# A turn and one other piece in front of each share of the picks, in a recommendation tower with one-hot lookups

**Profiler page.** One profiled execution on the slowest core, in us unless ns is written; L12 is line 12 of the kernel. 1 busy time (PEld: TensorE's weight loads), 2 busy tenths in 40 slices (PEclk: granted clock), 3 DMA queues, 4 the chain that ended last, 5 costly groups with the idle time before them and its releaser, 6 DMA issues.

```text
span 396.5 us, 13967 instructions
## 1 busy us (share of the span) xinstructions
PE 358.0 (90%) x6221; PEld 324.5 (82%) x6221; DVE 226.0 (57%) x323; ACT 182.1 (46%) x507; POOL 267.2 (67%) x290
## 2 busy tenths in 40 slices
PE   0758879996999999999999999999999899998876
PEld 0657869996899999899889989998889778786876
DVE  3899788895856588346634573556445553112040
ACT  3595463445135362355534553555345626435332
POOL 3777777777777777777777777777777777770000
PEclk9999999998999999999999999999999999999699
DMA  7999753434233233333423133233442221110000
GB/s 195 251 249 253 136 124 93 137 86 113 67 91 91 77 94 78 78 87 91 84 81 89 53 90 81 67 86 86 83 88 57 61 57 55 53 56 15 0 3 2
DMA packets 24475, 36.07 MB, mean 91 GB/s; under 512 B 6909, under 2 KB 18173, under 8 KB 24417
## 3 DMA queue, kind: packets, MB, share of 16 engines
q1 hardware_dynamic: 14930, 15.16, 17.9%
q0 software_dynamic: 9024, 18.50, 17.1%
q10 hardware_dynamic: 462, 1.54, 1.4%
HBM read 35.16 MB, written 0.01 MB: 89 GB/s over the span
## 4 chain that ended last, share of the span: by engine, by line
PE 65%; POOL 20%; issue 8%; DMA 3%; ACT 3%; DVE 1%
POOL rows_in L488 20%; PE pick_ps L527 11%; PE pick_ps L529 10%; PE mlp_ps L594 10%; PE gram_ps L546 9%; PE turn_ps L510 7%; PE mlp_ps L610 6%; PE mlp_ps L590 4%; PE mlp_ps L575 3%; DMA rows_in<-tbl,ids_sb 2%; PE mlp_ps L563 2%; DMA ids_sb<-ids 1%; PE mlp_ps L621 1%; ACT pairs_row L694 1%; ACT vecs L865 1%
## 5 line engine op out<-in xcount | busy, mean ns | idle before, releaser
L488 POOL DMA_INDIRECT rows_in<-tbl,ids_sb x282 | 266.4, 945 | 90.0 <-issue 83.5
L731 DVE TENSOR_TENSOR hots<-id_rows,row_of 125x1024 fp32r<-125x1024 int32 (+1 forms) x145 | 167.9, 1178 | 94.4 <-PE pick_ps L529 93.1
L527 PE MATMUL pick_ps<-hots,tab_hi 125*128 125x256 f32 x558 | 160.7, 318 | 17.7 <-DVE hots L731 17.3
L529 PE MATMUL pick_ps<-hots,tab_lo 125*128 125x256 f32 x558 | 142.7, 285 | 0.0
L527 PEld LDWEIGHTS pick_ps<-hots,tab_hi 125*128 125x128 f32 x558 | 107.7, 193 | 21.8 <-issue 18.4
L529 PEld LDWEIGHTS pick_ps<-hots,tab_lo 125*128 125x128 f32 x558 | 108.2, 194 | 0.8
L865 ACT COPY vecs<-turn_ps 128x128 f32<-128x128 f32 (+3 forms) x140 | 61.6, 521 | 53.1 <-PE turn_ps L510 51.8
L510 PE MATMUL turn_ps<-ident,rows_in 128*128 128x128 f32 x298 | 49.5, 286 | 10.4 <-DMA rows_in<-tbl,ids_sb 5.8
L546 PEld LDWEIGHTS gram_ps<-vecs 128*26 128x26 f32 x4096 | 44.0, 103 | 17.1 <-issue 4.4
L546 PE MATMUL gram_ps<-vecs 128*26 128x26 f32 x4096 | 53.4, 191 | 5.0 <-issue 1.8
L594 PE MATMUL mlp_ps<-pairs_col,w_pairs 117*128 117x256 f32 (+1 forms) x192 | 45.2, 372 | 0.0
(11 more groups left out here) (54 smaller groups left out, 179.4 us busy)
## 6 DMA issues: line engine op xcount, KB each, us to landing
id_rows<-id_columns SPq DMA_DIRECT2D x32, 256.0 KB
rows_in<-tbl,ids_sb POOLq DMA_INDIRECT x282
rows_in<-dense SPq DMA_DIRECT2D x16, 64.0 KB
vecs<-tbl SPq DMA_DIRECT2D x2, 448.0 KB
w_pairs<-W_top SPq DMA_DIRECT2D x3, 234.0 KB
w_pairs<-tbl SPq DMA_DIRECT2D x1, 560.0 KB
hidden<-tbl SPq DMA_DIRECT2D x1, 560.0 KB
w_sb<-W_top SPq DMA_DIRECT2D x1, 512.0 KB
```

The costliest lines, as they stand in the source:

```text
L488: nc.gpsimd.indirect_dma_start(rows_in[:, k % E_RING, i, :], None, tables[f], bass.IndirectOffsetOnAxis(ap=ids_sb[:, t * F + f:t * F + f + ...
L527: nc.tensor.matmul(out, tab_hi[0:KR, chunk_at[i] + c, :], hots[0:KR, a % HOT_RING, k, :], start=(c == 0), stop=False)
L529: mm = nc.tensor.matmul(out, tab_lo[0:KR, chunk_at[i] + c, :], hots[0:KR, a % HOT_RING, k, :], start=False, stop=(c == chunks[i] - 1))
L731: nc.vector.tensor_tensor(hots[0:KR, a % HOT_RING, 0:w, :], id_rows[0:KR, u % ID_RING, at:at + WIDE].unsqueeze(1).to_broadcast([KR, w, WIDE]),
```

**Timings so far.**

- time, median of three runs: 399.36 us (398.74 to 401.42)
- profiled execution, its own time: 398.28 us
- its span in the profile: 396.5 us
- TensorE busy (matmuls): 358.0 us, 90%
- VectorE busy: 226.0 us, 57%
- ScalarE busy: 182.1 us, 46%
- GpSimd busy: 267.2 us, 67%
- chain that ended last: TensorE 65%, GpSimd 20%, issue 8%, DMA 3%, ScalarE 3%, VectorE 1%

**Computes.**

```python
e = jnp.stack([tbl_0[ids[:, 0]], ..., tbl_25[ids[:, 25]]], axis=1)      # (2048, 26, 128)
sd = jnp.einsum('bfd,bd->bf', e, dense)
ss = jnp.einsum('bfd,bgd->bfg', e, e)
pairs = ss[:, iu, ju]                                                   # iu, ju: upper triangle, k=1
z = jnp.concatenate([dense, sd, pairs], axis=1)
h = jnp.concatenate([z, dense], axis=1)                                 # (2048, 607)
h = jnp.maximum(h @ W_top1 + b_top1, 0.0)                               # 512 wide
h = jnp.maximum(h @ W_top2 + b_top2, 0.0)                               # 256 wide
y = h @ W_top3
```

**Patch.**

`mixed` takes a list of lists instead of a list of pieces, and `between` puts the n-th turn and the n-th other piece of a quarter into one of these lists. The picks are divided into as many shares as there are lists, one share behind each.

```diff
     def mixed(picks, others):
 
         out = []
-        for n, piece in enumerate(others):
-            out += [piece] + picks[-(-len(picks) * n // len(others)):-(-len(picks) * (n + 1) // len(others))]
+        for n, pieces in enumerate(others):
+            out += pieces + picks[-(-len(picks) * n // len(others)):-(-len(picks) * (n + 1) // len(others))]
         return out if others else list(picks)
...
         turns = [("turn", t + 1, g) for g in range(len(members[t + 1])) if TURN_AFTER[g] == i
                  ] if t + 1 < TILES else []
-        return mixed(picks, mixed(after[t, i], turns))
+        pieces = after[t, i]
+        return mixed(picks, [turns[n:n + 1] + pieces[n:n + 1] for n in range(max(len(turns), len(pieces)))])
```

**After the run.** The edit cost 0.74% of the run time.

| | before | after |
|---|---|---|
| time, median of 20 runs | 398.35 us (395.85 to 402.22) | 401.36 us (399.15 to 405.12) |
| ratio, 95% interval | | 1.0074 (1.0051 to 1.0097) |
| profiled execution, its span | 396.5 us | 398.5 us |
| TensorE busy | 358.0 us | 360.4 us |
| chain that ended last | TensorE 65%, GpSimd 20%, DMA 3% | TensorE 76%, GpSimd 6%, DMA 5% |

The kernel is slower by 0.74%, some 3 us. The single runs of either kernel are spread over 6 us. The spans of the two profiled executions differ by 2.0 us, so this pair of traces shows two of the three.

What follows compares the result with a forecast made beforehand. The prediction took GpSimd's gathers to set the pace where the change acts, with TensorE 90% busy. The 4 us saved lay off the path except 0.2: 399.36 - 0.2, about 399.1 us, range 397.4 to 401.4 us.

Steps and rivals of the forecast that it cites:

- GpSimd's gathers set the pace where the change acts: At 308 us, tile 13's fourth group: its gather lands at 312.1 us after TensorE stood idle for 1.38 us.
- Each place where two runs of picks (one-hot products) are joined saves 0.08 us on TensorE: Tiles 2 to 12: some 50 turns get a piece beside them, saving about 4 us of TensorE switches, off the path.
- TensorE comes earlier and waits longer for the same gather: At the turn at 312 us: TensorE waits 1.4 + 4 us; only 0.2 us is saved behind it in tile 12.
- Waiting costs nothing beyond the wait: Implied at the turn at 312 us: the longer wait, 1.4 + 4 us, was given no further cost.
- The strongest way to be slower: Closer pieces wait for ScalarE and VectorE, over 1 us in each of tiles 2 to 12, about 405 us; chance 0.07.

**Why the prediction was wrong.**

The prediction was "no measurable change", 399.1 us; measured were 401.36 us against 398.35, a ratio of 1.0074 (1.0051 to 1.0097). The main cause of the slowdown is one load of ids (256 KB, the last of 35; from these ids VectorE makes the one-hot tiles). TensorE's own progress sends it; in the profiled execution of the new order it goes out 0.54 us before the issue of the last gather of tile 12's fourth group, for whose turn (its transpose) TensorE is about to wait. With that load alone left out the kernel took 397.69 us, 0.9984 of before (0.9954 to 1.0014); with it held until the next group had been turned, and nothing left out, 397.46 us, 0.9981 (0.9944 to 1.0018).

1. *GpSimd's gathers set the pace where the change acts.* Right, and more so than said: in the new order TensorE waits for them at tiles 11 and 12 already (0.93 and 5.00 us), not only at tile 13.

2. *Each place where two runs of picks (one-hot products) are joined saves 0.08 us on TensorE, about 4 us in all.* Over-sized, by about a factor of two. From the first turn of tile 4 to the third of tile 11 TensorE took 159.2 us before and 158.6 after, 0.93 of it a wait for a gather: about 1.5 us saved, where 0.08 us for each of the some 34 joins there makes 2.7. The 0.08 us was read from starts that stand 0.20 and 0.12 us apart. The same rows have durations: the three matmuls start at 303.85, 304.05 and 304.17 and take 0.36, 0.28 and 0.28 us, so that they end at 304.21, 304.33 and 304.45, 0.12 us apart each. The first one began earlier, under the tail of the piece before it, which runs from 303.49 to 304.09 us; no 0.08 us was lost there. The Trainium skill ("TensorE: Matmul & The Clock Gate", "Step-by-step: what each phase is for") says that the drain of one matmul overlaps the fill of the next. These rows agree, with modelled ends. What the 1.5 us saved are made of is not shown. The piece before, in the kernel before:

```profile
303.49 0.60 PE L563 MATMUL mlp_ps<-ident,gram 128*128 128x128 f32 x4
```

3. *TensorE comes earlier and waits longer for the same gather, so the time stays.* This is the step that failed. It took the landing of the gather as given by GpSimd's pace. But the loads of ids follow TensorE's progress, and the gathers land later beside them: coming 2.6 us earlier to the third turn of tile 12, TensorE had the load sent 2.45 us earlier (287.62 instead of 290.07 us), and the gather then took 5.35 us to land instead of the 2.50 of the kernel without that load. With the load left out the step holds: TensorE waited 2.49 us at that turn, where it waited 0.29 us in the kernel before, and came to tile 13's fourth turn at 312.14 us in both. The Trainium skill's "DMA: Bandwidth & Descriptors" ("Queues, rings and completion order") says that each DMA engine takes packets from the queues that have work by turns. The counts by queue show no such turns: from 290.0 to 291.2 us of the new order the gathers' queue began no packet and the other 92, and from 291.0 to 293.5 us of the old order none against 174. Whether gather packets stood ready in those stretches is not shown.

4. *Waiting costs nothing beyond the wait.* Implied, and wrong too. In the 5.00 us idle stretch TensorE's clock was halved, and it worked at 1.2 GHz until about 297.5 us. From the fourth turn of tile 12 to the first of tile 13 it needed 10.5 us (293.55 to 304.04), against 9.0 us (290.93 to 299.95) with the load left out and the clock whole: 1.5 us for the clock, 2.6 us for the late landing. Of these 4.1 us, 2.0 are left at tile 13's fourth turn (314.12 against 312.14 us): with the load left out TensorE waited 1.57 us there, which it did not when it came late. The same 2.0 us is the difference of the spans of before and after.

5. *The strongest way to be slower was pieces that wait for ScalarE and VectorE.* Not seen: TensorE's waits from 100 to 320 us in the kernel after are 6.2 us for gathers and 0.5 us for nothing shown, none for ScalarE. The other early suspect, tile 0, where a table's conversion now comes one share earlier, fell as well: with tile 0 put back to the old order the kernel still took 401.38 us (1.0079, 1.0042 to 1.0116).

What stays open: why the median of the new order pays for this load and that of the old one does not, and how often either meets such a collision. The 1.5 us saved on TensorE bring it closer to the gathers, but the lead of 2.6 us in the two profiled executions is not theirs: at tile 4's first turn it was 2.7 us already (106.29 against 108.95 us). It came from what looks like the same collision, at tile 3, which of these two only the execution of before had: a load of ids went out 0.35 us before the issue of a gather, the gather took 5.74 us to land, and TensorE waited 3.58 us and then worked at half clock for 3.4 us. So the old order can collide too; that the saving tips the balance is argued, not shown. A collision was in the profiled execution of the new order and of the new order with tile 0 put back, at the same gather, with a wait of 5.0 us in both. An execution with the old order in tiles 1 to 12 had one too, at tile 11 (a wait of 2.91 us), and the new order with the last load held had a wait of 1.89 us for a gather at tile 9. Without any of the loads from tile 3 on, the two orders took 398.39 and 397.97 us, so the order itself is worth nothing that these runs can tell from zero.

**What to carry to other kernels.**

Where two streams run at almost the same pace, an engine that is made faster may catch up with the other, and what it triggers on its way (here a load by its progress) moves with it and may hit the very transfer it waits for; look at what is issued in the microseconds before that transfer, at the new phase. Tie a load that has time (here its data is first read some 32 us later, at 319.52 us of the profiled execution) to an event behind the critical transfer: one added wait gave back the 3 us. And before a difference of start times is called a cost, add the durations and compare the ends.

**What the runs showed of the hardware that was not expected.**

A gather of 64 KB that lands 2.50 us after its issue took 5.35 and 5.44 us in two executions where a 256 KB load on another queue went out 0.5 to 0.6 us before it, and another one took 5.31 us where the load went out 0.37 us after it.

The length of an idle stretch alone did not tell whether TensorE's clock fell. Waits for a gather of 5.00 and 4.99 us, in a TensorE that was otherwise nearly always busy, were each followed by 1.2 GHz for about 4 us of work. So was one of 2.91 us at tile 11, with the old order there (granted clock 0.85 and 0.90 in the windows from 260 and from 280 us), and so were shorter ones: 2.03 us in the new order without the loads of ids from tile 3 on (0.91 from 280 to 300 us), 1.57 us in the new order with the last load of ids left out (0.91 from 300 to 320 us), and 1.89 us with that load held back (0.56, 0.50, 0.50 and 0.73 in the 4 us stretches from 228 to 244 us, with TensorE busy throughout). One of 2.49 us, with the last load left out, was not followed by it (1.00 from 280 to 300 us), nor was one of 2.61 us in the old order without the loads from tile 3 on (1.00 from 280 to 300 us). The 13.7 us at half clock after the wait of 1.89 us did not show in the time: that execution took 397.35 us.
